# A third of the first 27 fields multiplied on GpSimd, and 25 stores in place of 37

**Profiler page.** How to read it: one execution, slowest core, us unless ns; L and a number is a source line. 1 busy time by engine, 2 the same in 40 slices (tenths; PEclk the granted TensorE clock), 3 DMA queues, 4 the chain that set the end, 5 groups by cost and what they waited for, 6 DMA issues and landing times.

```text
span 394.0 us, 1569 instructions
## 1 busy us (share of the span) xinstructions
PE 142.2 (36%) x600; PEld 110.4 (28%) x600; DVE 339.3 (86%) x78; ACT 30.1 (8%) x52; POOL 0.7 (0%) x6
## 2 busy tenths in 40 slices
PE   5995443535253434434352524422522300000000
PEld 3873323324242423233242423322422300000000
DVE  3999999999999999999999999898988989893000
ACT  3121010100001010101010010100000000000000
POOL 0000000000000000000000000000000000000000
DMA  8999999999999999999999999999999999999995
GB/s 289 415 429 435 435 429 442 433 424 442 422 453 437 438 413 434 456 421 456 404 450 450 398 456 440 409 450 427 433 444 427 433 450 404 450 444 409 444 439 231
DMA packets 7398, 167.41 MB, mean 425 GB/s; under 512 B 2272, under 2 KB 2272, under 8 KB 3040
## 3 DMA queue, kind: packets, MB, share of 16 engines
q1 hardware_dynamic: 7248, 167.31, 98.9%
q10 hardware_dynamic: 144, 0.02, 0.0%
HBM read 3.48 MB, written 163.84 MB: 425 GB/s over the span
## 4 chain that ended last, share of the span: by engine, by line
DVE 48%; DMA 32%; issue 10%; PE 1%; SPq 0%; DVEq 0%
DVE ring L130 48%; DMA out_dram<-ring 31%; DMA x_sb<-in_r_inputs_dram 1%; PE proj_ps L177 1%; PE xT_ps L163 1%; SPq L97 0%; DVEq L125 0%; DVEq L122 0%
## 5 line engine op out<-in xcount | busy, mean ns | idle before, releaser
L130 DVE TENSOR_TENSOR ring<-x_sb,proj_ps 128x6400 f32<-128x6400 f32 (+3 forms) x78 | 339.3, 4422 | 20.0 <-DMA out_dram<-ring 13.4
L177 PE MATMUL proj_ps<-w_sb,xT 32*128 32x32 f32 x400 | 94.6, 396 | 168.7 <-DVE ring L130 168.7
L177 PEld LDWEIGHTS proj_ps<-w_sb,xT 32*128 32x128 f32 x400 | 88.9, 323 | 191.0 <-issue 190.6
L163 PE MATMUL xT_ps<-ident,x_sb 128*32 128x128 f32 x200 | 51.7, 414 | 4.4 <-DMA x_sb<-in_r_inputs_dram 4.4
L148 ACT COPY xT<-xT_ps 32x512 f32<-32x512 f32 (+2 forms) x51 | 28.8, 566 | 270.1 <-PE xT_ps L163 270.1
L163 PEld LDWEIGHTS xT_ps<-ident,x_sb 128*32 128x32 f32 x200 | 21.5, 128 | 13.8 <-issue 4.4
L148 ACT ACT_TABLE_LOAD x1 | 1.3, 1283 | 1.2 <-PEq L204 1.2
L109 POOL TENSOR_SCALAR_AFFINE_SELECT ident<-ident 128x128 f32<-128x128 f32 x1 | 0.3, 292 | 0.2 <-POOL ident L107 0.2
L107 POOL MEMSET ident<- 128x128 f32 x1 | 0.2, 204 | 0.3 <-POOLq L204 0.3
L204 POOL MEMSET const-bfloat16-1.0<- 128x1 bf16 x1 | 0.1, 101 | 0.0
L204 POOL MEMSET const-uint8-127<- 128x1 uint8 x1 | 0.1, 101 | 0.0
## 6 DMA issues: line engine op xcount, KB each, us to landing
out_dram<-ring SPq DMA_DIRECT2D x13, 7200.0 KB, 35.6
out_dram<-ring SPq DMA_DIRECT2D x3, 4000.0 KB, 16.9
out_dram<-ring SPq DMA_DIRECT2D x2, 5600.0 KB, 20.7
out_dram<-ring SPq DMA_DIRECT2D x6, 1600.0 KB, 10.3
out_dram<-ring SPq DMA_DIRECT2D x4, 2400.0 KB, 12.3
out_dram<-ring SPq DMA_DIRECT2D x3, 3200.0 KB, 14.1
out_dram<-ring SPq DMA_DIRECT2D x1, 6400.0 KB, 23.0
out_dram<-ring SPq DMA_DIRECT2D x1, 4800.0 KB, 18.1
```

The costliest lines, as they stand in the source:

```text
L130: nc.vector.tensor_tensor(out=ring[:, slot * ROW:(slot + fields) * ROW].rearrange("p (i j e) -> p i j e", i=fields, e=E), in0=x_sb[:, x_co ...
L163: last = nc.tensor.transpose(xT_ps[:, half + i * P:half + (i + 1) * P], x_sb[:, (a + i) * E:(a + i + 1) * E], ident[:, :])
L177: last = nc.tensor.matmul(proj_ps[:, bank + i * E:bank + (i + 1) * E], xT[:, half + i * P:half + (i + 1) * P], w_sb[:, f * E:(f + 1) * E], ...
```

**Starting point.**

| | before |
|---|---|
| median of the timed runs | 396.15 us |
| the profiled execution | 396.05 us, span 394.0 us |
| VectorE busy | 339.3 us (86%) x78 |
| TensorE matmul busy | 142.2 us (36%) |
| ScalarE busy | 30.1 us (8%) |
| GpSimd busy | 0.7 us |
| share of the 16 transfer engines, queue of loads and stores | 98.9% |
| HBM read, written | 3.48 MB, 163.84 MB: 425 GB/s over the span |
| packets | 7398 |
| stores (issues of out<-ring) | 37, those of nine fields landing 35.6 us after issue |

**Computes.**

```python
# x: (512, 50, 32) float32, w: (50, 32, 32) float32
proj = jnp.einsum('bfe,feg->bfg', x, w)
out = proj[:, :, None, :] * x[:, None, :, :]      # (512, 50, 50, 32)
return out.reshape(512, 2500, 32)                 # 163.84 MB
```

**Change tried.** GpSimd multiplies fields 2, 5, 8, ..., 26 (nine of the first 27). TensorE writes their projections to two PSUM banks of their own (four instead of six remain for the others), and ScalarE copies each to SBUF for GpSimd. The lots are cut so that a GpSimd field ends its lot. The stores are of 3, 4, 6, 7, 7, then 9 fields; a store with GpSimd fields in it waits for them as well. In the first 27 fields VectorE multiplies field by field.

```diff
--- before.py
+++ after.py
@@ -4,12 +4,12 @@
 
 P = 128
 RING = 27
-LOTS = [1, 3] + [4] * 49
-BANKS = 6
+LOTS = [1, 2] + [3] * 8 + [1] + [4] * 43
+
+POOL = list(range(2, 27, 3))
+BANKS = 4
 IN_FLIGHT = 8
-CHUNKS = [1, 1, 1, 1, 2, 2, 2, 2, 2, 3, 3, 3, 4,
-          4, 4, 5, 5, 6, 3,
-          7, 7, 8, 5] + [9] * 13 + [2]
+CHUNKS = [3, 4, 6, 7, 7] + [9] * 19 + [2]
 
 
 def spans(counts):
@@ -34,9 +34,12 @@
     assert all(a // RING == (b - 1) // RING for a, b in chunks)
 
 
-    cuts = sorted({a for a, _ in lots} | {a for a, _ in chunks} | set(range(0, FIELDS, F)) | {FIELDS})
-    pieces = list(zip(cuts, cuts[1:]))
-    pieces_until = {b: k + 1 for k, (_, b) in enumerate(pieces)}
+
+    cuts = sorted({a for a, _ in lots} | {a for a, _ in chunks} | set(range(0, FIELDS, F)) | set(range(RING))
+                  | {FIELDS})
+    pieces = [(a, b) for a, b in zip(cuts, cuts[1:]) if a not in POOL]
+    pieces_until = [sum(e <= b for _, e in pieces) for b in range(FIELDS + 1)]
+    pool_until = [sum(f < b for f in POOL) for b in range(FIELDS + 1)]
     lot_of = [n for n, (a, b) in enumerate(lots) for _ in range(a, b)]
     chunk_of = [c for c, (a, b) in enumerate(chunks) for _ in range(a, b)]
 
@@ -62,9 +65,12 @@
         w_sb = sb("w_sb", [E, ROW])
         ident = sb("ident", [P, P])
         xT = sb("xT", [E, 2 * 4 * P])
+        proj_sb = sb("proj_sb", [P, len(POOL) * E])
 
         xT_ps = ps("xT_ps", [E, 2 * 512])
         proj_ps = ps("proj_ps", [P, BANKS * 512])
+
+        pool_ps = ps("pool_ps", [P, 2 * 512])
 
         x_head_loaded = sem("x_head_loaded")
         x_tile_loaded = sem("x_tile_loaded")
@@ -77,6 +83,8 @@
         xT_ready = sem("xT_ready")
         projected = sem("projected")
         filled = sem("filled")
+        proj_copied = sem("proj_copied")
+        pool_filled = sem("pool_filled")
         stored = [sem(f"stored{s}") for s in range(IN_FLIGHT)]
 
         w_fields = w_sb[:, :].rearrange("e (f g) -> e f g", g=E)
@@ -95,6 +103,8 @@
 
                         sp.wait_ge(stored[c % IN_FLIGHT], times_stored(c - IN_FLIGHT))
                     sp.wait_ge(filled, pieces_until[b])
+                    if pool_until[b] > pool_until[a]:
+                        sp.wait_ge(pool_filled, pool_until[b])
                     slot = a % RING
                     sp.dma_start(out_rows[:, a * ROW:b * ROW],
                                  ring[:, slot * ROW:(slot + b - a) * ROW]).then_inc(stored[c % IN_FLIGHT], 16)
@@ -108,6 +118,16 @@
                 pool.wait_ge(ident_zero, 1)
                 nc.gpsimd.affine_select(out=ident[:, :], in_=ident[:, :], compare_op=ALU.not_equal, fill=1.0,
                                         base=0, pattern=[[-1, P]], channel_multiplier=1).then_inc(ident_ready, 1)
+                pool.wait_ge(x_head_loaded, 16)
+                pool.wait_ge(x_tile_loaded, 16)
+                for k, f in enumerate(POOL):
+                    pool.wait_ge(proj_copied, k + 1)
+                    nc.gpsimd.tensor_tensor(
+                        out=ring[:, f * ROW:(f + 1) * ROW].rearrange("p (j e) -> p j e", e=E),
+                        in0=x_sb[:, 0:ROW].rearrange("p (j e) -> p j e", e=E),
+                        in1=proj_sb[:, k * E:(k + 1) * E].rearrange("p (a g) -> p a g", a=1)
+                        .to_broadcast([P, F, E]),
+                        op=ALU.mult).then_inc(pool_filled, 1)
 
             @block.vector
             def _(dve):
@@ -138,6 +158,16 @@
             @block.scalar
             def _(act):
                 act.dma_start(w_fields[:, 0:4, :], w_rows[:, 0:4, :]).then_inc(w_head_loaded, 16)
+
+                def copy_projection(n):
+
+                    f = lots[n][1] - 1
+                    if f in POOL:
+                        k = POOL.index(f)
+                        act.wait_ge(projected, n + 1)
+                        nc.scalar.copy(proj_sb[:, k * E:(k + 1) * E],
+                                       pool_ps[:, (k % 2) * 512:(k % 2) * 512 + E]).then_inc(proj_copied, 1)
+
                 for n, (a, b) in enumerate(lots):
                     half = (n % 2) * 512
                     width = (b - a) * P
@@ -146,6 +176,8 @@
 
                         act.wait_ge(projected, n - 1)
                     nc.scalar.copy(xT[:, half:half + width], xT_ps[:, half:half + width]).then_inc(xT_ready, 1)
+                    if n >= 1:
+                        copy_projection(n - 1)
 
             @block.tensor
             def _(pe):
@@ -174,8 +206,14 @@
                         pe.wait_ge(filled, pieces_until[lots[n - BANKS][1]])
                     for i in range(b - a):
                         f = (a + i) % F
-                        last = nc.tensor.matmul(proj_ps[:, bank + i * E:bank + (i + 1) * E],
-                                                xT[:, half + i * P:half + (i + 1) * P],
+                        to = proj_ps[:, bank + i * E:bank + (i + 1) * E]
+                        if a + i in POOL:
+                            k = POOL.index(a + i)
+                            if k >= 2:
+
+                                pe.wait_ge(proj_copied, k - 1)
+                            to = pool_ps[:, (k % 2) * 512:(k % 2) * 512 + E]
+                        last = nc.tensor.matmul(to, xT[:, half + i * P:half + (i + 1) * P],
                                                 w_sb[:, f * E:(f + 1) * E], start=True, stop=True)
                     last.then_inc(projected, 1)
```

**Outcome.** About level: a run takes 0.17% more time than it did.

The changed kernel took 396.84 us (median of 16 runs, 396.61 to 397.3) against 396.17 us before (16 runs, 395.86 to 396.55): a ratio of 1.0017, 95% interval 1.001 to 1.0023. It is 0.67 us slower.

A forecast was written before the change was run, and what follows sets the result against it. The prediction took the kernel to be bound by its 163.84 MB of stores. With 1.6 us idle in the head, less 0.4 to 0.5 already lost, it put the net at about +1 us: 397.0 us, range 395.4 to 398.4.

The forecast's parts named there:

- the late first store: Head: first store waits for field 2 on GpSimd, issued at about 11.6 us instead of 7.97; net about +1 us.
- The idle time: Head: transfer engines idle from 11.3 us, when loads end, to about 12.9 us, when store data begin; 1.6 us lost.
- 0.4 to 0.5 us which the kernel before was said to lose anyway: Head, 10 to 16 us: the present kernel already loses this, moving 401 instead of 433 GB/s.
- The price of a GpSimd product: GpSimd in the head: 3.65 us for 1,600 elements, scaled from a select over 128 elements in 0.29 us.
- The later stores were safe: After the first store: fields ready at about 15.3 to 15.5 us, while the first store's data run until 18.5.
- fields made faster by a second engine bought nothing: VectorE's fields: 1.82 us to fill against 1.89 us to store, so faster fields buy nothing except in the head.
- Twelve fewer transfers buy next to nothing: Store queue: small early stores ran within 1% of the late rate for 24 us, so fewer transfers gain almost nothing.
- slower by over 0.2%: Whole run: the outcome given chance 0.46, against 0.40 for within 0.2% and 0.14 for faster by over 0.2%.
- The named way to the other side: Store queue and head: larger stores leave fewer bubbles and a full queue, shortening the head; 395.0 us; faster by over 0.2% 0.14.

**Why the time was forecast right, from a sum whose terms were wrong.**

The measured time, 396.84 us, lies 0.16 us from the forecast of 397.0, and the direction is right. But the net of +0.67 us is made of three terms of 0.7 to 1 us each. The runs take the change apart in three steps:

| step | time | difference |
|---|---|---|
| the kernel before | 396.06 us | |
| with GpSimd's fields, their lots, banks and copies, 37 old stores | 397.04 us | +0.98 |
| then 26 larger stores, still with one field in the first | 396.14 us | -0.90 |
| then the first store of three fields: the change | 396.84 us | +0.70 |

(The last row was timed on another occasion, with its kernel before at 396.17 us; so the steps add up to +0.78 and the direct comparison gives +0.67. No run had the larger stores without GpSimd's fields, so the steps hold in this order.)

**The main cause of the loss that the forecast named is right: the late first store.** It was said that the first store, waiting for three fields with the third on GpSimd, would go out at about 11.6 us instead of 8, after the loads have ended, and that the transfer engines would idle in between, for a net loss of about 1 us that nothing behind could give back. The store went out at 11.43 us, the transfer engines were idle for 0.99 us in all between the loads' packets and the store's, and a first store of one field, with no idle time there, takes back 0.70 us. A wait for three fields in the kernel without any GpSimd field (store at 12.00 us, 1.35 us idle) costs 1.17 us, so the size of the first store does it, and not GpSimd's speed: VectorE alone would have had the three fields ready at about the same time.

Two terms of this step were mis-sized in opposite directions. The idle time was put at 1.6 us, from 11.3 to 12.9 us. The engines fell idle one after another from 11.0 to 11.67 us, and the data came at 12.27 us, 0.84 us after the issue and not 1 to 1.5. Against that the forecast took off 0.4 to 0.5 us which the kernel before was said to lose anyway, because it moves 401 instead of 433 GB/s from 10 to 16 us. Its packets leave no idle time there. The price of a GpSimd product, 3.65 us, was scaled from another operation on 128 elements, and that it lies within 2% of the measured 3.58 us is luck.

Two more readings held. The later stores were safe: the second went out at 14.95 us (15.5 was said), while the first one's data ran until 18.14. And fields made faster by a second engine bought nothing: with the old stores the kernel became no faster.

**"Twelve fewer transfers buy next to nothing" is the step that failed.** The forecast read that stores of one to three fields ran within 1% of the late rate over 24 us, and let the 1% go. The small and medium stores go on far beyond those 24 us, and each store has its price in the full queue: with the 19 stores of nine fields cut in three, the same bytes took 2.45 us more, 0.064 us for each of 38 stores. The packets show it too: a row of 19,200 bytes takes 0.714 us and one of 57,600 bytes 2.126 us, so each row of a store has about 0.008 us of its own, whatever its length, and with 128 rows on 16 engines that is the 0.064 us. For the twelve that the change saves this is 0.77 us; the direct step, eleven stores fewer, measured 0.90 us. On transfer engines that are full all the time a percent of rate is a percent of time.

**The cost of GpSimd's part was not in the sum at all.** GpSimd's part of the change under the old stores, with the first store at 7.75 us and no gap, took 0.98 us more than the kernel before. It is not contention: 34 us of GpSimd products for which nothing waits leave VectorE's product at 1.81 us and the time at 396.31 us (before: 396.16), and the broadcast form of the product gives 396.18 (before: 396.02). Lots, banks and the copies by ScalarE, with VectorE multiplying, come to 396.32 us (before: 396.03), an excess of 0.29 us that cannot be told from nothing.

The rest, about 0.7 us, shows mostly at the end of the run. The time of an execution less its span has a median of 2.49 to 2.56 us in the four kernels that have GpSimd's products in the ring, and of 2.07 to 2.11 us in the others: 0.4 to 0.5 us behind the last instruction or ahead of the first. The DMA packets of the profiled executions go on behind the span, and there the kernels differ in one thing, the last packet of a queue that carries instructions. In the seven other kernels it has 8 KB, takes 0.31 to 0.49 us and ends at most 2.28 us after the last instruction. In the four it has 16 KB and takes 0.93 to 1.31 us, and the time less the span follows its end, at 0.21 to 0.22 us below it:

| kernel with GpSimd's fields and | this packet ends after the last instruction | time less span |
|---|---|---|
| 26 stores, one field in the first | 2.70 us | 2.49 us |
| the 37 old stores | 2.77 us | 2.56 us |
| 25 stores: the change | 2.95 us | 2.73 us |
| 63 stores, nine fields cut in three | 3.07 us | 2.85 us |

With the 37 old stores another packet of 8 KB of instructions comes right behind the last store's data, and the last instruction ends 1.25 us after that data, against 0.93 us in the other ten kernels: 0.32 us more, inside the span. So the records point to the loading of the last instructions for most of what looks like the price of an engine in the chain. This is read from the traces and not shown by an experiment, and the cause stays open: no run changed the length of a program alone, the records don't say whose instructions these are, and no run took the stores' waits for GpSimd away, since the stores need them.

**Two errors cancelled.** The forecast left out +0.98 us and -0.90 us and kept +1, so its sum came out near by luck. With what the runs and traces show, an estimate is +0.70 for the head, -0.77 for twelve stores, +0.29 for lots, banks and copies (not told from nothing) and +0.40 for the time outside the span (2.49 less 2.09), +0.62 in all, where +0.67 was measured. The chance was put highest on slower by over 0.2%; the measured ratio of 1.0017 lies just within 0.2%.

**The named way to the other side**, that larger stores leave fewer bubbles and the head comes out shorter, was half real. Larger stores did give time back, row by row in the full queue and not in the head, but not enough to cross: even with the late store mended the kernel only drew level (396.14 against 396.06 us).

**Nothing lay in the later ring.** Three coarse stores to each turn of the ring leave VectorE idle twice as long (28.5 us for free slots), while both kernels move 435 GB/s from 60 to 380 us.

**What to carry to other kernels.**

Where the transfer engines are full from end to end, look for the moment at which they run dry: the first store should hold the least that can be sent before the loads end, however large the stores behind it are. Then price the number of stores by a run with more of them, since a rate that looks the same within 1% is the whole size of such a change. When an added engine seems to cost time although nothing waits longer in the span, compare the time less the span of the kernels first: here about half of the 0.98 us lies outside it, where the last packet of instructions lands later too.

**What the runs showed that was not expected.**

- A store costs the full queue 0.064 us (38 more stores of the same bytes, +2.45 us), far less than its own time to land in an idle one. The Trainium skill, "DMA: Bandwidth & Descriptors", section "Anatomy of one DMA — SWDGE (gpsimd) path", fits 2.0 us plus the bytes at 436 GB/s to one transfer. It was fitted to transfers issued by GpSimd, and these stores are issued by SyncE; an estimate by it for the first store of the change (2.46 MB) is 7.6 us, and the trace has 7.1 us from issue to landing. So a fixed part of that order shows here where the queue is empty, as at 11 us, and 0.064 us where it is full.
- The difference between the time and the span is no constant: its median is 2.07 to 2.11 us in seven kernels and 2.49 to 2.56 us in the four with GpSimd's products in the ring, where the last packet of instructions has 16 KB instead of 8 and lands 2.70 to 3.07 us after the last instruction. A difference of half a microsecond between two spans is then not the difference of the times: the spans of the profiled executions before and after differ by 0.2 us, the medians of the times by 0.67.
- GpSimd's 34 us beside VectorE's products, with one of VectorE's operands in PSUM, left VectorE's 1.81 us per field as it was, and the time within what can be told from nothing (396.31 against 396.16 us).
